# Spreading the first two units' B in float32, ahead of the second tile's convolution

### Which function is being tuned?

```python
def _mamba(x, W_in, conv_w, conv_b, W_xproj, W_dt, b_dt, A_log, D, W_out):
    xr, z = jnp.split(x @ W_in, 2, axis=-1)              # 192 channels each
    ...                                                  # causal depthwise conv, 4 taps, along L
    xr = silu(conv + conv_b)
    dbl = xr @ W_xproj
    dt = softplus(dbl[..., :6] @ W_dt + b_dt)
    Bm, Cm = dbl[..., 6:22], dbl[..., 22:]               # 16 states
    A = -exp(A_log)
    # per token t, channel e, state n:
    #   h = exp(dt*A[n]) * h + (dt*x) * B[n];   y = sum_n h*C[n]
    y = ys + xr * D
    return (y * silu(z)) @ W_out
...
x_in = jnp.concatenate([x_norm, x_norm[:, ::-1]], axis=0)   # both directions
```

### What does the change do?

- Units 0 and 1 (EARLY_UNITS) spread B from dbc's float32 rows 32:64 (the second of the three copies) with the float32 selection matrix, right behind tile 0's dt matmuls. Units from 2 on use the split as before.
- Tile 1's convolution moves from before the first unit into PLAN: its first half into unit 0 (all four taps at once), its second into units 1 and 2 (two taps each). The entries behind it move back by up to three units.
- The first "rest" is now two subtractions, rows 64:96 on VectorE and rows 0:32 on GpSimd, and leaves rows 32:64 alone; the one on VectorE no longer waits for the store of B and C to DRAM. The first "lowest" goes from VectorE to GpSimd.
- ScalarE makes the first decay before "middle" and the two next ones behind it; tile 1's convolution and silu leave the place before the first unit.

```diff
-FIRST = [("cen", 0), ..., ("xp", 0, 0), ("dt", 0),
-         ("conv", 1)]
+EARLY_UNITS = 2
+FIRST = [("cen", 0), ..., ("xp", 0, 0), ("dt", 0)]
 PLAN = [
-    (1, "xp", 1, 0, 0), (3, "xp", 1, 0, 1), (6, "dt", 1, 0), (6, "dt", 1, 1), (8, "conv", 3, 0), (11, "conv", 3, 1),
-    (15, "conv", 5, 0), (18, "conv", 5, 1), (23, "dt", 2, 0), (23, "dt", 2, 1), (25, "xp", 0, 1, 0),
-    (27, "xp", 0, 1, 1), (28, "conv", 4, 0), (31, "conv", 4, 1), (36, "dt", 3, 0), (36, "dt", 3, 1),
+    (0, "conv", 1, 0), (1, "conv", 1, 1), (4, "xp", 1, 0, 0), (6, "xp", 1, 0, 1), (9, "dt", 1, 0), (9, "dt", 1, 1),
+    (11, "conv", 3, 0), (14, "conv", 3, 1), (17, "conv", 5, 0), (20, "conv", 5, 1), (24, "dt", 2, 0),
+    (24, "dt", 2, 1), (26, "xp", 0, 1, 0), (28, "xp", 0, 1, 1), (29, "conv", 4, 0), (32, "conv", 4, 1),
+    (36, "dt", 3, 0), (36, "dt", 3, 1),
...
+def steps_of(name, *job):
+    if name == "conv" and job[0] == 1:
+        return 1 if job[1] == 0 else 2
+    return STEPS.get(name, 1)
...
-MID_LAG, LOWEST_LAG = 5, 6
+def mid_lag(b, d):
+    return 4 if (b, d) == (1, 0) else 5
...
                 tile, n = divmod(k, N_ST)
-                if k == first_product(tile):
+                if k < EARLY_UNITS:
+                    copy = slice(2 * N_ST, 4 * N_ST)
+                    if k == 0:
+                        left(pe, J("xp", 0, 0, 1))
+                    for th in range(2):
+                        mm = pe.matmul(bu[:, k, cols(th)], pick_f[copy, n:n + 1].to_broadcast([2 * N_ST, 128]),
+                                       dbc[copy, 0, cols(th)], start=True, stop=True)
+                    mm.then_inc(spread, 1)
+                    return
+                if k == max(first_product(tile), EARLY_UNITS):
...
             for th in range(2):
                 dt_job(0, th)
-            for th in range(2):
-                for j in range(TAPS):
-                    conv_job(1, th, j)
+            for k in range(EARLY_UNITS):
+                spread_b(k)
             pe.wait_ge(set_up, 4)
-            spread_b(0)
             pe.wait_ge(loaded[3], 16 * LOADS[3])
             for k in range(UNITS):
-                spread_b(k + 1)
+                if k + 1 >= EARLY_UNITS:
+                    spread_b(k + 1)
                 front(k)
...
             def middle(b, d):
-                act.wait_ge(st_rest, i + 1)
+                act.wait_ge(st_rest, i + 2)
...
+            act.wait_ge(set_up, 5)
+            decay(0)
             middle(0, 0)
-            act.wait_ge(set_up, 5)
-            for k in range(A_RING - 1):
+            for k in range(1, A_RING - 1):
                 decay(k)
-            for th in range(2):
-                conv_left(1, th)
-            silu(1)
...
+        def first_rest(engine, eng, rows):
+            eng.wait_ge(st_high, 1)
+            if rows.start == 0:
+                eng.wait_ge(c_stored[0], 16)
+            engine.tensor_tensor(dbc[rows, 0, :], dbc[rows, 0, :], st[rows, 0, :], ALU.subtract).then_inc(st_rest, 1)
...
+            first_rest(nc.gpsimd, pool, slice(0, 32))
+            lowest(nc.gpsimd, pool, 0)
             for k in range(UNITS):
                 b_product(k + B_AHEAD)
...
-            rest(nc.vector, dve, 0)
+            first_rest(nc.vector, dve, slice(64, 96))
             dt_times_x(nc.vector, dve, 0)
-            lowest(nc.vector, dve, 0)
```

More of the change, by code:

```diff
@@ L64 @@
 STEPS = {"conv": TAPS, "xp": 2, "out": 2}
-FIRST = [("cen", 0), ("var", 0), ("cen", 1), ("var", 1), ("conv", 0), ("conv", 2), ("xp", 0, 0), ("dt", 0),
-         ("conv", 1)]
+EARLY_UNITS = 2
+FIRST = [("cen", 0), ("var", 0), ("cen", 1), ("var", 1), ("conv", 0), ("conv", 2), ("xp", 0, 0), ("dt", 0)]
 PLAN = [
[3 rows of a table removed]
+    (0, "conv", 1, 0), (1, "conv", 1, 1), (4, "xp", 1, 0, 0), (6, "xp", 1, 0, 1), (9, "dt", 1, 0), (9, "dt", 1, 1),
+    (11, "conv", 3, 0), (14, "conv", 3, 1), (17, "conv", 5, 0), (20, "conv", 5, 1), (24, "dt", 2, 0),
[2 rows of a table added]
     (38, "xp", 1, 1, 0), (40, "xp", 1, 1, 1), (43, "z", 0, 0), (44, "z", 0, 1), (46, "cen", 2, 0), (47, "cen", 2, 1),
@@ L88 @@
 JOBS = [f + (th,) for f in FIRST for th in range(2)] + [p[1:] for p in PLAN]
-DONE_AT = {p[1:]: p[0] + STEPS.get(p[1], 1) for p in PLAN}
+def steps_of(name, *job):
+    if name == "conv" and job[0] == 1:
+        return 1 if job[1] == 0 else 2
+    return STEPS.get(name, 1)
+DONE_AT = {p[1:]: p[0] + steps_of(*p[1:]) for p in PLAN}
 CONVS = [j[1] for j in JOBS if j[0] == "conv" and j[2] == 0]
@@ L396, in front @@
                 for at, name, *job in PLAN:
-                    if name == "conv" and at <= k < at + TAPS:
-                        conv_job(*job, k - at)
+                    if name == "conv" and at <= k < at + steps_of(name, *job):
+                        taps = TAPS // steps_of(name, *job)
+                        for j in range(taps * (k - at), taps * (k - at) + taps):
+                            conv_job(*job, j)
                     if name == "xp" and at <= k < at + 2:
@@ L588, in front @@
                         xp_left(*job)
-                    if done + MID_LAG == k and name == "xp" and job[2] == 1:
+                    if name == "xp" and job[2] == 1 and done + mid_lag(*job[0:2]) == k:
                         middle(*job[0:2])
@@ L708, in front @@
                             rest(nc.gpsimd, pool, SEQS.index(tuple(job[0:2])))
-                        if done + LOWEST_LAG == k:
+                        if done + mid_lag(*job[0:2]) + 1 == k:
                             lowest(nc.gpsimd, pool, SEQS.index(tuple(job[0:2])))
```

### What did one profiled run look like?

How to read it: one execution, slowest core, us unless ns; L and a number is a source line. 1 busy time by engine, 2 the same in 40 slices (tenths; PEclk the granted TensorE clock), 3 DMA queues, 4 the chain that set the end, 5 groups by cost and what they waited for, 6 DMA issues and landing times. The chain is left out here.

```text
span 1094.4 us, 9566 instructions
## 1 busy us (share of the span) xinstructions
PE 1010.2 (92%) x3234; PEld 365.6 (33%) x3234; DVE 895.0 (82%) x588; ACT 531.4 (49%) x557; POOL 889.4 (81%) x362
## 2 busy tenths in 40 slices
PE   7899999999999998999996979899999999999568
PEld 2233333333333332333332323323333333333122
DVE  1299999989999998999999999800587798989982
ACT  5766757876775774667666646120303013011212
POOL 0089999989998999899989999500498989999990
PEclk9989999989999998999999999979999999999679
DMA  3345667646676665765556875276786897956102
GB/s 92 120 161 177 224 190 181 188 162 207 213 195 179 193 233 171 192 195 182 190 201 182 202 229 209 70 184 96 159 131 119 148 161 134 170 91 83 37 0 82
DMA packets 115872, 173.25 MB, mean 158 GB/s; under 512 B 64506, under 2 KB 77536, under 8 KB 115824
## 3 DMA queue, kind: packets, MB, share of 16 engines
q1 hardware_dynamic: 112368, 165.66, 58.4%
q10 hardware_dynamic: 3456, 6.99, 2.2%
HBM read 147.91 MB, written 11.23 MB: 145 GB/s over the span
## 5 line engine op out<-in xcount | busy, mean ns | idle before, releaser
L723 POOL TENSOR_TENSOR hc<-h,c_rep 128x1024 f32<-128x1024 f32 x191 | 446.7, 2358 | 34.3 <-DVE h L776 31.0
L776 DVE TENSOR_TENSOR_SCAN h<-a,bu 128x1024 f32<-128x1024 f32 x192 | 434.6, 2281 | 14.7 <-issue 0.9
L455 PE MATMUL y_ps<-hc,ident 128*128 128x512 f32 x768 | 372.7, 610 | 10.1 <-POOL hc L723 9.3
L611 ACT ACTIVATE a<-dt,a_neg 128x1024 f32<-128x1024 f32 x192 | 217.8, 1145 | 120.1 <-DVE h L776 119.6
L455 PEld LDWEIGHTS y_ps<-hc,ident 128*128 128x128 f32 x768 | 141.8, 191 | 207.9 <-issue 175.3
L1265 POOL TENSOR_TENSOR prod_p<-vw,at 128x3584 f32<-128x3584 f32 x18 | 130.4, 7244 | 82.4 <-ACT at L1220 81.1
L763 DVE TENSOR_TENSOR bu<-bu,u 128x1024 f32<-128x1024 f32 x145 | 175.6, 1211 | 17.4 <-PE bu L425 17.3
L733 POOL TENSOR_TENSOR b_rep<-b_rep,u 128x1024 f32<-128x1024 f32 x47 | 110.8, 2357 | 48.4 <-DMA b_rep<-bc_d 48.4
L1120 PE MATMUL sc_ps<-x,w_up 128*64 128x480 f32 (+3 forms) x672 | 142.2, 574 | 0.0
L1120 PE MATMUL sc_ps<-x,w_low 96*64 96x480 f32 (+6 forms) x672 | 136.5, 556 | 0.0
L1208 ACT ACTIVATE sc<-sc_ps,rel 128x512 f32<-128x512 f32 x24 | 16.5, 688 | 223.6 <-PE sc_ps L1120 223.6
(11 more groups left out here) (130 smaller groups left out, 823.2 us busy)
## 6 DMA issues: line engine op xcount, KB each, us to landing
c_rep<-bc_d SPq DMA_DIRECT2D x128, 512.0 KB, 4.0
c_rep<-bc_d SPq DMA_DIRECT2D x128, 256.0 KB, 4.1
b_rep<-bc_d SPq DMA_DIRECT2D x32, 512.0 KB, 5.3
vw<-v_d SPq DMA_DIRECT2D x24, 532.0 KB, 8.5
x<-qk SPq DMA_DIRECT2D x66, 140.0 KB, 4.5
b_rep<-bc_d SPq DMA_DIRECT2D x30, 256.0 KB, 5.1
scores_d<-sc ACTq DMA_DIRECT2D x48, 98.0 KB
at<-scores_d SPq DMA_DIRECT2D x48, 98.0 KB, 4.7
```

Source lines behind the costliest of these rows:

```text
L455: mm = pe.matmul(y_ps[:, cols(th)], ident[:, :], hc[:, k % HC_RING, cols(th)], start=(n == 0 and d == 0), stop=(n == N_ST - 1))
L611: nc.scalar.activation(a[:, k % A_RING, :], dt[:, tile % 2, :], ACT.Exp, scale=a_neg[:, kind_of(tile), n:n + 1]).then_inc(exp_done, 1)
L723: nc.gpsimd.tensor_tensor(hc[:, k % HC_RING, :], h[:, k % H_RING, :], c_rep[:, k % C_RING, :], ALU.mult).then_inc(hc_done, 1)
L776: nc.vector.tensor_tensor_scan(scan_order(h[:, k % H_RING, :], d), scan_order(a[:, k % A_RING, :], d), scan_order(bu[:, k % 2, :], d), 0.0 ...
```

### What were the times without the change?

| | |
|---|---|
| median of 3 runs | 1095.59 us (1095.55 to 1096.8) |
| profiled execution, its own time | 1097.0 us |
| its span | 1094.4 us, mean granted TensorE clock 0.964 |
| VectorE busy | 895.0 us (82%) |
| GpSimd busy | 889.4 us (81%) |
| TensorE busy | 1010.2 us (92%) |
| ScalarE busy | 531.4 us (49%) |
| first scan, last scan start | 52.04 us, 692.4 us |
| one scan, one product on VectorE | 2281 ns, 1211 ns |
| one read-out on GpSimd | 2358 ns |
| granted clock, 40 to 50 and 50 to 60 us | 0.83 and 0.80 |

### What did the forecast say?

VectorE's chain of product and scan was taken to set the pace at the start; scan 0 would come 6.5 us earlier and about 6.3 us stay: 1095.6 - 6.3 = 1089.3 us, range 1087.6 to 1093.0.

### What happened to the run time?

The edit cost 0.63% of the run time.

The changed kernel takes 1101.44 us (median of 15 runs, 1097.81 to 1107.91), the kernel before 1095.91 us (15 runs, 1092.74 to 1099.38). The ratio is 1.0063, with a 95% interval of 1.0048 to 1.0078: slower by 5.5 us by the medians and 6.9 us by the ratio, where 6.3 us less were forecast.

A forecast was written before the change was run, and what follows sets the result against it.

The forecast's parts named there:

- VectorE sets the pace at the start and the first scan comes 6.5 us earlier: Scan stage's start: VectorE leads product and scan, its first product held 4.76 us by TensorE; scan 0 near 45.5, not 52.04.
- The two spreads follow the dt matmuls and take 2.2 to 3 us for unit 0: TensorE before unit 0: spreads start at 41.34, unit 0 needs 4 records, there by 43.5 to 44.4; first product at 44.2.
- GpSimd pays 2 x 2.35 us ahead of its first product and catches up: GpSimd at the start: two split subtractions first, first read-out near 51.3 instead of 54.41, 3.1 us earlier; caught up in six units.
- The ring of four decays covers the late silu: ScalarE, first decays: second tile's silu now among them with two table loads (2 x 1.3 us), covered by four buffered decays.
- the way to the other side: TensorE stands in second tile's projection until late silu (near 60), spreads late, GpSimd the bound, lead lost: about 1098 us; slower 0.04.
- The remaining work is the same, so about 6.3 us should stay to the end: From the first scans to the kernel's end: work unchanged, so about 6.3 us of the early start stay, giving 1089.3 us.

### Why was the prediction wrong?

The kernel was forecast 6.3 us faster and came 0.63% slower. The main cause of the outcome is a place in GpSimd's program: pushing the second tile's projection three units back (units 1 and 3 became 4 and 6) put the last subtraction of its bfloat16 split two units later, where u, a b_rep product and a read-out stand directly ahead of it. It ends at 106.5 us where it ended at 98.7 before; TensorE's first spread of the second tile waits 4.9 us for it, TensorE's granted clock falls to half before the wait is over and stays there for about 7 us, and units 15 to 23 take 8.0 to 8.4 us more than before. With that one subtraction moved ahead of its three neighbours, and every other engine's program the same, those units lost 1.5 us, and the ratio to the kernel before went from 1.0063 (1.0087 when run again) to 1.0026. With the new places of the work alone, and no early spread, the kernel took 1106.99 us against 1095.76 and TensorE waited the same 4.9 us, so the early spread is not needed for the loss. It is the largest single loss and not the only one: of 15.4 us lost up to unit 48 in the second trace of the changed kernel, this place accounts for 6.9; the rest lies at the start (2.7), at units 18 to 23 (1.5) and at units 23 to 48 (4.3).

- **VectorE sets the pace at the start and the first scan comes 6.5 us earlier.** Right in kind, 0.9 us too much. Scan 0 came 3.35 and 6.77 us earlier in the two traces of the changed kernel, but part of both figures arose ahead of the first dt matmul, in work that the change does not touch. From that matmul to scan 0 it took 7.02 us in both, for 12.68 us before: the change is worth 5.65 us there. That the second trace is near 6.5 is luck, since it was 1.1 us ahead before the changed part began.
- **The two spreads follow the dt matmuls and take 2.2 to 3 us for unit 0.** Wrong: the passes of dt and of the spread are interleaved in the trace (below), so the spread of unit 0 was there at 40.4 us, 2.1 us after the first dt matmul began, and did not hold the first product. What held it was u = dt*x, which took 2.95 us instead of 1.22 beside GpSimd's new subtraction. The first error was worth 0.9 us in the change's favour, the second 1.7 us against it; together they are the 0.9 us above.
- **GpSimd pays 2 x 2.35 us ahead of its first product and catches up.** Right in kind: its subtractions took 2.6 and 2.1 us, and its first read-out started at 50.10 in the second trace, 4.3 us earlier than before (54.41), where 3.1 were forecast (51.3, a time that the prediction's rows do not give); less the 1.1 us ahead of the changed part it is 3.2. From there to unit 5 no scan waited.
- **The ring of four decays covers the late silu.** Half right. No decay came late, but TensorE, after 3.0 us of waiting for a scan, stood 1.1 us more for the silu in the second tile's projection; unit 6 came 2.4 us and unit 8 2.7 us later than in step with unit 5. This is the way to the other side that the prediction named, with its 1098 us. It ate 2.7 us at most (with the new places alone, and the silu in its old place, 1.0 us is lost there too) and is not what turned the sign. TensorE ran at half clock there (0.51 from 59 to 66 us), but so did the kernel before (0.50), so the clock is not the difference.
- **"The remaining work is the same, so about 6.3 us should stay to the end."** This is the step that failed. The work is the same; its places are not. The split of the second tile is a chain over three in-order engines (projection on TensorE, copy on ScalarE, remainder on GpSimd, middle on ScalarE, last part on GpSimd, spread on TensorE), and its last link came to stand two units later while the spread that wants it stayed at unit 16. The kernel before had 3.3 us in hand there; the link now ends 7.8 us later. The prediction put the cost of the new places at nothing and looked at no row of the units whose work was pushed back; with the new places alone it measured 11 us.
- **What the wait costs.** The prediction has no such term. A wait of 4.9 us of TensorE cost 6.5 to 6.9 us of scans, by the run with the subtraction moved; the rest fits the granted clock, which was 0.53 in the 7 us from 105 us on, but no run separates it. The drop of the clock agrees with the Trainium skill, "TensorE: Matmul & The Clock Gate", section "HAM oscillation — how this bites in real kernels": a TensorE left waiting for its data starts the next group of matmuls throttled.

What stays open: with the subtraction moved the kernel is still slower by 0.26% (0.04 to 0.48%), though its first scan is 5.8 us earlier. So no kernel here is faster than the one before: with the early spread alone, and the convolution whole behind it, it took 1096.35 us against 1095.76 (ratio 0.9985 to 1.0026), and its 5.65 us were gone by unit 5, in waits of VectorE for TensorE's spreads of units 2, 3 and 5. The trace of the kernel with the subtraction moved has 2.8 us lost up to unit 15, 1.5 to unit 23 and 4.3 to unit 48, and 2.4 won back behind. The 4.3 us belong to the work's new places (with the old ones, and the early spread, 0.7). 2.0 of them fall at unit 24, in every kernel with the new places; of the others, taking back the fifth tile's convolution and the projection before it only moved them to other units. In the traced executions the two kernels come out level (last scan +0.4 us, 1097.13 and 1097.0 us in all), while the medians, 1098.75 and 1093.71 us, differ by 5 us: one trace is of an execution below its kernel's median, the other of one above it. What the untraced executions lose was not seen.

### What carries over to other kernels?

When work is moved back to free the start, write down for each moved chain when its last link is wanted and when it ends in the trace of before, on every in-order engine; the slack there (here 3.3 us) is all that the move may spend. Place the link that another engine waits for ahead of its neighbours that nobody waits for yet: one subtraction moved past three others was worth 6.5 to 6.9 us. Count a stall of TensorE at more than its length when a dense stretch follows, as here (4.9 us of wait). And before two traces are compared at the start, look whether they are level at the last instruction that the change leaves alone: here they were up to 3.4 us apart there in one and the same kernel.

### What did the runs show of the hardware that was not expected?

**Matmuls on different rows of the array ran together.** The second trace of the changed kernel, TensorE's dt (6 rows from partition 96) and the float32 spread (32 rows from partition 32):

```profile
38.25 0.66 PE L377 MATMUL f_ps<-dbc,w_dt 6*128 6x512 f32 x1 [0.78 <-ACT dbc L528]
38.38 0.69 PE L438 MATMUL bu<-dbc,pick_f 32*128 32x512 f32 x1
...
38.75 0.59 PE L377 MATMUL f_ps<-dbc,w_dt 6*128 6x512 f32 x1
38.91 0.59 PE L438 MATMUL bu<-dbc,pick_f 32*128 32x512 f32 x1
...
39.18 0.59 PE L377 MATMUL f_ps<-dbc,w_dt 6*128 6x512 f32 x1
39.34 0.59 PE L438 MATMUL bu<-dbc,pick_f 32*128 32x512 f32 x1
```

In program order all of dt stands first, yet each pass of the spread starts 0.13 to 0.16 us behind one of dt and overlaps it. The four passes of dt take 1.95 us from the first start to the last end, as they did alone in the kernel before: beside them four passes of the spread cost almost no time. The Trainium skill, "TensorE: Matmul & The Clock Gate", section "Packing small matmuls — row/col tiling", describes it: the weights of a matmul on other row groups are loaded ahead while one is in flight, and both run in the array at once. The trace agrees, with overlaps of about 0.4 us. On the order it differs: that section has matmuls start and end in program order, and by the records here the spread's first two passes start (38.38, 38.91) before dt's third (39.18).

**A VectorE operation stood still for a GpSimd one.** In the changed kernel's first trace:

```profile
43.66 2.58 POOL L713 TENSOR_TENSOR dbc<-dbc,st 32x1024 f32<-32x1024 f32 x1 [43.21 <-DMA bc_d<-dbc]
...
44.38 2.94 DVE L727 TENSOR_TENSOR u<-dt,xr 128x1024 f32<-128x1024 f32 x1
```

The same u took 1.22 us before. It ends at 47.32, 1.1 us behind GpSimd's end at 46.24. The products bu x u, whose first input lies in PSUM, took 1.21 to 1.23 us beside GpSimd throughout. The Trainium skill, "SBUF — State Buffer", section "SBUF: two separate sides", says that a VectorE operation with two SBUF inputs and a GpSimd operation reading SBUF take a shared port pair as a whole, and the later one waits for the end. The trace agrees.
